# Order of the tiles in the last expert stage: the shared expert's tiles all ahead of the routed ones

### Which function is being tuned?

```python
def _L3_ffn_ref(x, Wr, W1s, b1s, W2s, b2s, W1p, b1p, W2p, b2p):
    B, S, D, F, E, K = (8, 1024, 128, 512, 8, 2)
    gelu = lambda t: jax.nn.gelu(t, approximate=False)
    shared = gelu(x @ W1s + b1s) @ W2s + b2s
    rw = jax.nn.softmax(x @ Wr, axis=-1)
    topw, topi = jax.lax.top_k(rw, K)
    topw = topw / jnp.sum(topw, axis=-1, keepdims=True)
    mask = jnp.sum(jax.nn.one_hot(topi, E, dtype=topw.dtype) * topw[..., None], axis=-2)
    h = gelu(jnp.einsum('bsd,edf->bsef', x, W1p) + b1p)
    priv = jnp.einsum('bsef,efd->bsed', h, W2p) + b2p
    routed = jnp.einsum('bsed,bse->bsd', priv, mask)
    return shared + routed
...
    x = x + _L3_ffn_ref(_layernorm(x, axis=-1), ...)
```

### What was edited?

The order of the tiles becomes 16 shared, then 39 routed. Everything that follows from `seq` moves with it: which weights a tile takes, when its input is normalised, when the routed loads and stores happen. In the vector engine's loop the condition `i > spot[PAIR_TILES - 1]` holds for no shared tile any more, so `joined` stays 0 and all 16 groups are combined in the loop after the tiles.

```diff
     seq = list(range(PAIR_TILES))
     if shared:
-        seq = [-1, -2] + seq + [-1 - g for g in range(2, groups)]
+        seq = [-1 - g for g in range(groups)] + seq
     tiles = len(seq)
     spot = {j: i for i, j in enumerate(seq)}
     by_all = lambda i: seq[i] < 0
```

### What did one profiled run look like?

How to read it: one execution, slowest core, us unless ns; L and a number is a source line. 1 busy time by engine, 2 the same in 40 slices (tenths; PEclk the granted TensorE clock), 3 DMA queues, 4 the chain that set the end, 5 groups by cost and what they waited for, 6 DMA issues and landing times. The chain is left out here.

```text
span 4385.8 us, 49372 instructions
## 1 busy us (share of the span) xinstructions
PE 3274.3 (75%) x14716; PEld 2498.7 (57%) x14716; DVE 2422.2 (55%) x6397; ACT 1641.3 (37%) x3088; POOL 1275.8 (29%) x1281
## 2 busy tenths in 40 slices
PE   5735665997784896767888888888888767639983
PEld 4633544765563785555666666666666534428862
DVE  6744335665553675845455554555545566637774
ACT  3622334665462673112223222222222233327762
POOL 0461115215305224722122111111211102442257
PEclk7656787787775997658888888888888866669996
DMA  4113332311001674210000000000000041127722
GB/s 130 53 45 109 119 125 78 109 37 46 27 6 39 219 245 131 71 55 1 1 0 0 0 0 0 0 0 0 0 0 0 6 131 34 34 78 236 245 82 71
DMA packets 196925, 281.01 MB, mean 64 GB/s; under 512 B 64055, under 2 KB 118727, under 8 KB 196704
## 3 DMA queue, kind: packets, MB, share of 16 engines
q1 hardware_dynamic: 162768, 197.49, 14.9%
q0 software_dynamic: 33936, 81.06, 5.7%
HBM read 195.29 MB, written 83.15 MB: 63 GB/s over the span
## 5 line engine op out<-in xcount | busy, mean ns | idle before, releaser
L1119 ACT ACTIVATE e_g_full<-e_hid,e_bias_t 128x512 f32<-128x512 f32 x390 | 268.6, 689 | 344.3 <-PE e_hid L1274 306.2
L505 POOL DMA_INDIRECT rows_x<-e_rows,e_idx_a x192 | 191.0, 995 | 707.5 <-DVEq L496 651.7
L1191 DVE CAST e_x_hi<-e_misc 128x512 fp32r<-128x512 f32 x133 | 91.9, 691 | 336.5 <-PE e_misc L1268 336.5
L1065 POOL DMA_DIRECT2D rows_y<-e_yrow x117 | 64.7, 553 | 621.3 <-DVE e_yrow L1216 621.3
L1204 DVE TENSOR_TENSOR e_g_lo<-e_g_full,e_g_hi 128x512 fp32r<-128x512 f32 x357 | 236.0, 690 | 9.9 <-ACT e_g_hi L1124 2.7
L2456 POOL TENSOR_TENSOR sl_sw<-sl_sw,sl_mx 128x512 f32<-128x512 f32 x72 | 72.8, 1043 | 509.4 <-DVE sl_mx L2512 509.4
L505 POOL DMA_INDIRECT rows_x<-e_rows,e_idx_b x192 | 189.6, 987 | 58.5 <-issue 58.5
L1272 PE MATMUL e_hid<-e_x_hi,e_w1t 128*128 128x512 f32 x390 | 178.2, 457 | 31.4 <-issue 29.8
L1272 PE MATMUL e_ysum<-e_g_hi,e_w2t 128*128 128x512 f32 x390 | 165.5, 424 | 21.4 <-DVE e_g_lo L1204 21.4
L2776 PE MATMUL sl_bank<-sl_st,sl_in_t 128*128 128x256 f32 x768 | 172.3, 381 | 0.0
L1124 ACT ACTIVATE e_g_hi<-e_g_full 128x512 fp32r<-128x512 f32 x246 | 155.5, 632 | 33.1 <-PE e_ysum L1274 19.6
(11 more groups left out here) (553 smaller groups left out, 8770.7 us busy)
## 6 DMA issues: line engine op xcount, KB each, us to landing
e_w1t<-e_scr SPq DMA_DIRECT2D x78, 512.0 KB, 5.2
e_w2t<-e_scr SPq DMA_DIRECT2D x78, 512.0 KB, 4.2
e_xrow<-rows_x SPq DMA_DIRECT2D x117, 256.0 KB, 3.7
rows_y<-e_yrow POOLq DMA_DIRECT2D x117, 256.0 KB, 2.8
e_scr<-e_cut SPq DMA_DIRECT2D x32, 512.0 KB, 3.0
e_w1t<-e_scr SPq DMA_DIRECT2D x39, 256.0 KB, 2.9
e_w2t<-e_scr SPq DMA_DIRECT2D x39, 256.0 KB, 2.6
ca_adj_i<-in_adj SPq DMA_DIRECT2D x16, 256.0 KB, 2.9
```

Of the source, the lines that this page charges most:

```text
L505: pool.indirect_dma_start(c.rows_x[:], bass.IndirectOffsetOnAxis(ap=idx[:, n:n + 1], axis=0), self.xn[:, r % RROWS * GB + b, :], None, bou ...
L1119: act.activation(g_full[k][:], hid[k][:], ACT.Gelu, bias=biases(i)[:, j:j + 1]).then_inc(gelu_done, 1)
```

### How fast was the old version?

| | |
|---|---|
| time, median of 3 | 4394.37 us (4384.5 to 4396.86) |
| profiled execution | 4387.49 us, span 4385.8 us |
| TensorE matmul busy | 3274.3 us (75%) |
| VectorE busy | 2422.2 us (55%) |
| ScalarE busy | 1641.3 us (37%) |
| GpSimd busy | 1275.8 us (29%) |
| largest line of the chain that ended last | gathers of L633, 1% of the span |

### Faster or slower?

Change in run time: +1.8%.

| | before | after |
|---|---|---|
| time, median | 4391.18 us (4 runs, 4384.5 to 4396.86) | 4467.06 us (4 runs, 4465.67 to 4473.17) |
| profiled span | 4385.8 us | 4466.5 us |

The ratio is 1.0176 with a 95% interval of 1.0157 to 1.0195: the change costs about 76 us. Counted as a change from 4394.4 us, the median that the prediction started from, the range is +74 to +114 us, and the measured +75.9 us (interval 69 to 86 us) lies at its lower end.

The account below looks back on a forecast made before the run. The prediction took TensorE to bound the last stage during routed tiles, then GpSimd's gathers. From 4394.4 us it added 97 us for 14 moved tiles and subtracted 6 us for undisturbed gathers: 4485 us, range 4468 to 4508 us.

Parts of the forecast that it names:

- The 14 moved tiles cost 97 us, at 6.9 us each: Last stage: shared tiles moved ahead of the routed ones, no longer hidden under the gathers, add 97 us in all.
- ScalarE's four normalisations slow a shared tile: Shared tiles on ScalarE: four batches at 480 ns add 1.9 us to 4.7 us, making 6.6 us before gaps.
- The gathers give back 6 us: GpSimd's 128 gathers, run without neighbouring tiles at 1.32 us each, take 168 us in place of 174.
- "What comes back is small", with the gathers as the only term: Last stage: only the gathers running without neighbours return time, 6 us; the first weights bring nothing more.
- The lower clock that the upper end of the range stood for: Shared tiles in the last stage: a lower clock or ScalarE gaps could bring the time to 4508 us.
- The strongest way to the other side, gathers that shrink to about 80 us alone: GpSimd's gathers were slowed by tiles beside them; alone about 80 us, total about 4390 us; chances same 0.01, faster 0.01.

### Why the prediction had direction and cause right, and missed a term of the sum

The main cause is the lost overlap. Before, the last 14 shared tiles ran while GpSimd issued its 128 gathers, a stretch that lasts as long as the gathers do: 172.8 us with the tiles beside them, 167.1 us alone. After the change the same tiles stand ahead of the routed ones, where TensorE is never free, and push the first routed store back by 94.2 us. A kernel without any shared tile shows both prices: its last stage takes 453.8 us, against 479.9 us with 14 of the 16 hidden and 558.9 us with all of them in front. And with the old order of tiles, but the combination held back so that the gathers couldn't run beside the shared tiles, the kernel took 4449.66 us against 4388.48 us.

- **The 14 moved tiles cost 97 us, at 6.9 us each: right within 3 us.** The first routed store came 94.2 us later. The reason given, that ScalarE's four normalisations slow a shared tile, is also seen: tiles with a normalisation in ScalarE's order are 6.92 us apart, others 6.47, and TensorE waits some 0.48 us a tile for ScalarE's copy. But the 6.9 us were reached by adding up ScalarE's busy time to 6.6 us a tile, plus a guess for gaps, as if ScalarE set the pace. It is busy for only 16.93 us of 20; it is the place of the 1.64 us in its order that counts. So that 6.9 met 6.92 is in part luck. The missing part of the 97 us: the last four of the 14 steps had no normalisation ahead of them and took 6.47 us (1.8 us in all), and the first of the moved tiles finished 0.9 us sooner after the start of the stage than the routed tile in its place had.
- **The gathers give back 6 us: right.** They give back 5.7 us.
- **"What comes back is small", with the gathers as the only term: this step failed.** The prediction left out the drain, the quicker end of the last routed tiles when no tile follows. Before, TensorE interleaved them with first products of the shared tiles that followed, ScalarE and VectorE copied their results only after other work for those tiles, and the last three routed results came 6.92 us apart. With nothing behind them they came 4.44, 3.86 and 2.83 us apart, and the first gather started 9.6 us sooner than without this effect. Half of it, 4.8 us, lies between the last matmul of the last routed tile and its store (7.65 us before, 2.86 us after). With two shared tiles put back behind, 7.1 us of the 9.6 were lost again; with seven behind, all of it.
- **Total: 4485 us predicted, 4467.06 us measured, 1 us outside the range of 4468 to 4508 us.** The predicted change of 97 - 6 = +91 us, less the drain of 9.6, is +81 us, and less the 2.8 us by which the moved tiles were over-sized it is the +79.0 us by which the stages of the two traces differ (rounded terms). The medians differ by 75.9 us. The start of the stage moved by up to 11 us between traces with the same code ahead of it, which may account for the last 3 us; no run here resolves them. The lower clock that the upper end of the range stood for did not come: the granted clock was 1.00 in all stretches read from 3960 to 4250 us.
- **The strongest way to the other side, gathers that shrink to about 80 us alone, did not happen.** Without any shared tile they still took 168.6 us; no gather of the stage was shorter than 0.992 us.

Whether the gathers could be spread over other queues: in these traces all 128 are on GpSimd, one every 1.3 us, and another issuer was not tried. The Trainium skill, "GPSIMD Engine Reference", section "Key points", says that GpSimd is the only engine for indirect DMAs.

The Trainium skill, "ScalarE: Activation LUTs", section "What ACT_TABLE_LOAD costs", gives 186 ns + 0.833 ns an element for an activation, some 93 ns more for each pointer operand, and 93 ns of overlap between neighbours. An estimate from that page for the normalisation (128 elements, pointer scale and bias) is 186 + 107 + 186 = 479 ns, and 1.64 us for four in a row. The trace agrees: 480 ns, and 1.64 us for four.

### What carries over to other kernels?

When one engine works through a long serial list that only needs the first part of the work to be finished (here 128 gathers at 1.3 us, after the last routed result), put the independent work behind that point, as much as the list can hide: here 14 tiles of some 6.9 us cost 14 us when hidden and 93 us when not (the differences of 26.1 and 105.1 us to no shared tiles, less the 11.9 us that lie in front in the first case). Check also that the consumer keeps freeing buffers meanwhile: with a ring of 8 slots and nobody combining, the overlap ends after 16 gathers. And independent work right behind the last needed tile delays that tile in a program that works ahead. Holding that work back until the last needed result is stored would, as an estimate from the gaps above, start the gathers 8 to 10 us sooner; this was not tried.

### What did the runs show that had not been expected?

- The software pipeline that keeps TensorE full delays the last result by 9.6 us when other tiles follow, and half of that arises behind the last matmul, where two copies stand behind other work in the orders of ScalarE and VectorE.
- By the lengths of the stages, the 16 shared tiles cost the kernel before only 26.1 us, 12 of them for the two in front (by the medians of the whole kernel 37.9 us, 27 to 47).
- The start of the last stage differed by up to 11 us (3899.7 to 3910.8 us) between executions with the same code ahead of it, so in a kernel of this length effects of 5 us have to be read from the stage and not from the total.
